# First two groups of x of each attention block: load, statistics, root and rows issued in the stage ahead of the block

### What does this kernel compute?

```python
def reference(x, ...):                       # x: 4 x 2048 x 256, f32
    xn = _layernorm(x, axis=-1)
    s = _L0_attn_ref(xn, ...)                # per sequence of 2048 rows: Q, K, V = layer_norm(xn @ W + b);
                                             # tanh features, softmax weights over the sequence, linear attention,
                                             # a 5-tap grouped convolution, layer_norm, an MLP 256-1024-256, residual
    g = _silu(_L0_ffn_ref(xn, ...))          # layer_norm, causal attention over the 4, projection, residual,
                                             # layer_norm, top-2 of 16 experts (256-512-256), weighted sum, residual
    return x + s * g

def _layernorm(x, eps=1e-05):
    m = jnp.mean(x, axis=-1, keepdims=True)
    v = jnp.var(x, axis=-1, keepdims=True)
    return (x - m) / jnp.sqrt(v + eps)
```

### What does the change do?

The tiles that a block's opening needs (`xa`, `xstats`, `xmv`, `xnorm`, `xnb`) and their semaphores are allocated once, ahead of the front, in place of once per attention block. Four new functions hold the opening. For the first block they are called at the end of the front's streams, ahead of the routing stage; for the second block they are woven into the experts' streams from chunk 40 on, with the rows at the end of ACT's stream. Both attention blocks lose their opening.

```diff
+        xa_both = sb("xa", [P, 2, GROUP, E])
+        xa = [xa_both[:, p] for p in range(2)]
+        xstats = sb("xstats", [P, GROUP, 6])
+        xmv = [sb(f"xmv{p}", [P, GROUP, 2]) for p in range(2)]
+        xnorm = [sb(f"xnorm{p}", [P, 4, GROUP]) for p in range(2)]
+        xnb = sb("xnb", [P, BT, E])
...
+        def open_load(sp, b, g):
+            sp.dma_start(xa[g][:], x_groups[:, b * GROUPS + g]).then_inc(ax_in[g], 16)
+
+        def open_stats(dve, b, n):
+            g, k = n // GROUP, n % GROUP
+            if k == 0:
+                dve.wait_ge(ax_in[g], b * 32 + 16)
+            if b * BT + n >= 1:
+                dve.wait_ge(ax_mv, b * BT + n)
+            dve.bn_stats(xstats[:, k], xa[g][:, k]).then_inc(ax_stats, 1)
+            dve.wait_ge(ax_stats, b * BT + n + 1)
+            dve.bn_aggr(xmv[g][:, k], xstats[:, k]).then_inc(ax_mv, 1)
+
+        def open_roots(pool, b):
+            pool.wait_ge(ax_mv, b * BT + GROUP)
+            step = Chain(pool, ax_norm, b * 4 * GROUPS)
+            step.also(pool.tensor_scalar(xnorm[0][:, 3], xmv[0][:, :, 0], -1.0, None, ALU.mult))
+            step(pool.tensor_scalar(xnorm[0][:, 2], xmv[0][:, :, 1], EPS, None, ALU.add))
+            step(pool.tensor_tensor(xnorm[0][:, 0], xnorm[0][:, 2], neg_half[:, 0:GROUP], ALU.pow))
+            step(pool.tensor_tensor(xnorm[0][:, 1], xnorm[0][:, 3], xnorm[0][:, 0], ALU.mult))
+
+        def open_rows(act, b):
+            act.wait_ge(ax_norm, b * 4 * GROUPS + 4)
+            for k in range(GROUP):
+                act.activation(xnb[:, k], xa[0][:, k], ACT.Identity,
+                               bias=xnorm[0][:, 1, k:k + 1], scale=xnorm[0][:, 0, k:k + 1]).then_inc(axn_made, 1)
...
 # front
                     turns(sp, BT, 4, turn, 5)
+                    for g in range(2):
+                        open_load(sp, 0, g)
                     for q in (*ln2_out, *after_out):
...
                     turns(pool, BT, 3, turn, 5)
+                    open_roots(pool, 0)
...
                     turns(act, BT, 4, turn, 6)
+                    open_rows(act, 0)
...
                     turns(dve, BT, 4, turn, 6)
+                    for n in range(2 * GROUP):
+                        open_stats(dve, 0, n)
...
 # attention block
                         if b == first:
-                            for i in range(OPEN, LAG):
-                                opening(b, i)
                             for i in range(FIRST_STEPS):
...
-                        load_x(first, 0)
-                        load_x(first, 1)
                         if scatters:
...
 # experts
+            OPEN_AT = N_CHUNKS // 2
...
                         sp.dma_start(rows_in[p][:], chunk_of(buf_d, i)).then_inc(rows_loaded[p], 16)
+                        if OPEN_AT <= i < OPEN_AT + 2:
+                            open_load(sp, 2, i - OPEN_AT)
...
+                    open_rows(act, 2)
...
                         send(i)
+                        if i == OPEN_AT + 4 * GROUP:
+                            open_roots(pool, 2)
...
                             result_out(i - 1)
+                        if 0 <= i - OPEN_AT - GROUP < 2 * GROUP:
+                            open_stats(dve, 2, i - OPEN_AT - GROUP)
```

More of the change, by code:

```diff
@@ L184, in build @@
         gv_row, bv_row, ga_row = sb("gv_row", [P, E]), sb("bv_row", [P, E]), sb("ga_row", [P, E])
+        xa_both = sb("xa", [P, 2, GROUP, E])
[4 more added lines that the diff above has]
+        xnb = sb("xnb", [P, BT, E])
+        ax_in = [sem("ax_in0"), sem("ax_in1")]
+        ax_stats, ax_mv, ax_norm, axn_made = sem("ax_stats"), sem("ax_mv"), sem("ax_norm"), sem("axn_made")
+        x_groups = a["x"].rearrange("(g i p) e -> p g i e", i=GROUP, p=P)
+        def open_load(sp, b, g):
[21 more added lines that the diff above has]
+                               bias=xnorm[0][:, 1, k:k + 1], scale=xnorm[0][:, 0, k:k + 1]).then_inc(axn_made, 1)
         front_only = ExitStack()
@@ L854, in build @@
         front_only.close()
-        ax_in = [sem("ax_in0"), sem("ax_in1")]
-        ax_stats, ax_mv, ax_norm, axn_made = sem("ax_stats"), sem("ax_mv"), sem("ax_norm"), sem("axn_made")
         xt_done, xt_high, xt_made = sem("xt_done"), sem("xt_high"), sem("xt_made")
@@ L903, in mine @@
                     return sb(f"{name}_{first}", shape, dt, mem)
-                xa_both = mine("xa", [P, 2, GROUP, E])
-                xa = [xa_both[:, p] for p in range(2)]
                 alpha_t = xa_both[0:H].rearrange("h a i e -> h (a i e)")
[L909 to L912, removed]
                 gel_s = [mine(f"gel_{w}", [P, MLP // P, PAIR * P], F32R) for w in ("hi", "lo")]
@@ L1010, in _ @@
                     def _(sp):
-                        x_groups = a["x"].rearrange("(g i p) e -> p g i e", i=GROUP, p=P)
                         def load_x(b, g):
```

### What did one profiled run look like?

One profiled execution on the slowest core, in us unless ns is written; L12 is line 12 of the kernel. 1 busy time (PEld: TensorE's weight loads), 2 busy tenths in 40 slices (PEclk: granted clock), 3 DMA queues, 4 the chain that ended last, 5 costly groups with the idle time before them and its releaser, 6 DMA issues. The chain is left out here.

```text
span 2035.2 us, 37234 instructions
## 1 busy us (share of the span) xinstructions
PE 1805.6 (89%) x12776; PEld 1615.9 (79%) x12776; DVE 1370.6 (67%) x3573; ACT 818.9 (40%) x1945; POOL 961.6 (47%) x1500
## 2 busy tenths in 40 slices
PE   2699998299999998996999999999868999998998
PEld 1477776275898867995999999999856699975998
DVE  2698885653566535553777777777558488795786
ACT  1466664164233453231333333333247233472432
POOL 4466663066456465552656566566333133340431
PEclk7799998599999999998999999999979999999999
DMA  4454432123434123233333333332136012362121
GB/s 113 176 179 173 173 137 71 44 69 109 144 122 138 61 87 138 95 131 101 95 124 119 106 116 121 100 118 72 53 110 205 25 53 79 100 186 63 53 72 56
DMA packets 163510, 218.29 MB, mean 107 GB/s; under 512 B 22874, under 2 KB 144931, under 8 KB 161294
## 3 DMA queue, kind: packets, MB, share of 16 engines
q1 hardware_dynamic: 140574, 166.61, 25.5%
q0 software_dynamic: 18464, 49.49, 6.9%
q10 hardware_dynamic: 4304, 0.02, 0.1%
HBM read 114.94 MB, written 107.22 MB: 109 GB/s over the span
## 5 line engine op out<-in xcount | busy, mean ns | idle before, releaser
L1804 POOL DMA_INDIRECT picked_d<-h,home x160 | 162.7, 1017 | 193.1 <-DVE h L1849 158.6
L1731 ACT ACTIVATE hid<-bank 128x512 f32<-128x512 f32 x160 | 95.6, 597 | 333.7 <-PE bank L130 333.7
L128 PE MATMUL bank<-rows_hi,up_hi 128*128 128x256 f32 x640 | 189.0, 295 | 10.0 <-POOL up_lo L1798 7.7
L130 PE MATMUL bank<-rows_hi,up_lo 128*128 128x256 f32 x640 | 182.4, 285 | 0.0
L129 PE MATMUL bank<-rows_lo,up_hi 128*128 128x256 f32 x640 | 182.3, 285 | 0.0
L130 PE MATMUL bank<-down_hi,hid_lo 128*128 128x256 f32 x640 | 181.1, 283 | 0.0
L128 PE MATMUL bank<-down_hi,hid_hi 128*128 128x256 f32 x640 | 181.1, 283 | 0.0
L129 PE MATMUL bank<-down_lo,hid_hi 128*128 128x256 f32 x640 | 181.1, 283 | 0.0
L1138 POOL DMA_INDIRECT buf_d<-lt,to_row x128 | 134.2, 1048 | 85.5 <-POOL lt L1134 41.7
L1437 PE MATMUL bank<-wconv,knt 128*128 128x128 f32 x1280 | 154.5, 276 | 0.0
L1863 DVE TENSOR_TENSOR hid_lo<-hid,hid_hi 128x512 fp32r<-128x512 f32 x160 | 113.2, 715 | 56.5 <-ACT hid_hi L1731 53.2
(11 more groups left out here) (307 smaller groups left out, 5581.3 us busy)
## 6 DMA issues: line engine op xcount, KB each, us to landing
buf_d<-zeros SPq DMA_DIRECT2D x16, 1360.0 KB, 7.1
rows_in<-buf_d SPq DMA_DIRECT2D x80, 272.0 KB, 2.8
lt<-ln_d SPq DMA_DIRECT2D x128, 128.0 KB, 2.2
picked_d<-nothing SPq DMA_DIRECT2D x32, 512.0 KB, 3.3
job_picked<-picked_d SPq DMA_DIRECT2D x64, 256.0 KB, 2.9
x<-in_x SPq DMA_DIRECT2D x16, 512.0 KB, 4.3
after_d<-after SPq DMA_DIRECT2D x16, 512.0 KB, 2.9
ln_d<-ln SPq DMA_DIRECT2D x16, 512.0 KB, 2.9
```

The source lines that it names most:

```text
L128: pe.matmul(dst, hi, mhi, start=start and i == 0, stop=False)
L130: mm = pe.matmul(dst, lo, mhi, start=False, stop=end)
L1731: act.activation(dst[:, 2 * half:2 * half + 2].rearrange("p f c -> p (f c)"), bank[half][:], ACT.Gelu_apprx_tanh).then_inc(e_hid, 1)
L1804: pool.indirect_dma_start(picked_d, bass.IndirectOffsetOnAxis(home[i % TAG_RING][:, r:r + 1], axis=0), h2[p][:, r], None, bounds_check=PIC ...
```

### How fast was the old version?

| | before |
| --- | --- |
| time, median of 3 runs | 2038.44 us (2034.1 to 2043.3) |
| profiled execution | 2036.94 us, span 2035.2 us |
| PE busy | 1805.6 us (89% of the span) |
| DVE busy | 1370.6 us (67%) |
| POOL busy | 961.6 us (47%) |
| ACT busy | 818.9 us (40%) |

### Faster or slower?

The kernel now needs 0.72% less time.

| | before | after |
| --- | --- | --- |
| time, median of 7 runs each | 2038.44 us (2034.1 to 2043.4) | 2024.56 us (2018.1 to 2032.7) |
| ratio, 95% interval | | 0.9928 (0.9908 to 0.9947) |
| profiled execution | 2036.94 us, span 2035.2 | 2030.76 us, span 2029.0 |
| PE busy | 1805.6 us (89%) | 1812.5 us (89%) |
| DVE busy | 1370.6 us (67%) | 1375.7 us (68%) |

The ratio puts the gain at 14.7 us, with 10.8 to 18.8 as its interval.

What follows compares the result with a forecast made beforehand. TensorE's idle time at both attention blocks' heads was taken as the removable loss: 18.6 us gained, less 5 us paid back in the front, the experts nearly free, net 13.6 us, giving 2025 us, range 2017 to 2033.

Steps and rivals of the forecast that it cites:

- Heads: At the start of both attention blocks: TensorE's idle time shrinks by about 9.3 us each, 18.6 us together.
- Front: At the front's end: load only behind the last store, front ends near 366.4 us instead of 361.3, 5 us paid back.
- Experts: In the experts: eight statistics of some 0.6 us fit VectorE's 1.07 us wait per chunk, so the second opening is nearly free.
- Net and time: Whole kernel: 18.6 us gained less 5 us paid back, net 13.6 us, forecast 2025 us.
- The four terms: Two block heads gaining about 9.3 us each, the front paying back 5 us, the experts nearly free.
- The way to end slower: In the experts: TensorE waits in eight chunks, its clock falls, 25 us lost, about 2050 us; slower by over 0.5%: chance 0.03.
- The likelier misses: At the front's end and in the first loop: a longer front tail, or the lead not kept; no size given.

### Why was the prediction right, and where it was not?

The main cause of the measured 0.72% is TensorE's idle time at the head of both attention blocks. Taking the opening (load, statistics, roots and rows of the first groups) out of the blocks shortened the way from the end of routing to the first split tile's low part from 11.66 to 1.89 us, and the way from the experts' last result to the second block's first low part from 20.23 to 11.09 us: 18.9 us in all. Part of it is paid back: 4.87 us at the front's end and 2.68 us in the experts.

- **Heads: the idle head of each attention block was forecast to lose 9.3 us, 18.6 together.** They lost 9.77 and 9.14 us. With only the second block's opening moved the kernel took 2031.4 us, and with only the first block's 2031.6, against 2038.65 before. So each half is worth something by itself, and the two add up.
- **Front: 5 us were to be paid back, since the load can go out only behind the front's last store and the chain behind it then ends last.** It was 4.87 us. The load went out at 354.41 us, the rows ended on ScalarE at 366.08, and the routing that waits for every engine started at 366.39 in place of 361.58. The forecast's mechanism holds: with the load put ahead of all of the front's transfers, the stretch from the last logits to routing grew by only 2.0 us over the kernel before, though the front as a whole then ran later and routing started at 370.24.
- **Experts: the second opening was called "nearly free" there, since VectorE waits 1.07 us for TensorE before a chunk's result and a statistic takes some 0.6 us. This step failed.** The experts lost 2.68 us, in two steps of 1.34 us. The slack was read from an ordinary chunk; every fifth chunk is not one, since GpSimd then splits the next expert's weights. A statistic just ahead of that pushed VectorE's subtractions into GpSimd's operations: two of them, 0.69 and 0.95 us before, took 4.73 us. What VectorE does behind them came late, and at each of the two places TensorE waited 1.08 us for the low part of a later chunk's rows. With the statistics kept out of those chunks the stretch fell from 64.60 us back to 61.92, where it was 61.91 before the change. The Trainium skill states in "SBUF — State Buffer", section "Who interferes with whom", that a VectorE instruction with two SBUF inputs contends with a GpSimd instruction that reads SBUF, and that the order of issue decides who blocks. On the contention the traces agree: the two held subtractions ended 0.56 us behind GpSimd's cast and 0.54 us behind its subtraction, and one that ended before the cast took 0.69 us. On the order they agree only in part, as the first of the two was held although it started 0.31 us ahead of the cast.
- **Net and time: 13.6 us and 2025 us were forecast.** The four terms as the traces have them give 11.4 us, the measured ratio 14.7 us (10.8 to 18.8), the median 2024.56 us. The forecast lies between the two. That the median meets it so closely is in part luck: by the four terms it would be 2027 us, the missed 2.68 us are smaller than what one can tell from the times, and the 3.3 us between terms and ratio are not put down to any stage. The profiled pair shows 6.2 us, mainly because in its execution of after a stretch from batch 2 to batch 3 ran at a granted clock of 0.94 in place of 1.00 and took 141.6 us in place of 134.4 with the same instructions; with only one of the two openings moved the stretch took 135.8 and 136.4 us, between the two.
- **The way to end slower** (TensorE waiting in eight chunks, with its clock falling) occurred in part: it waited in two chunks, and the granted clock stayed at 1.00 there.
- **The likelier misses** (a longer end of the front, or a first attention loop that doesn't keep the lead) did not occur: from the last logits to the experts' second result it took 619.2 us in place of 626.7, so that the 4.9 us net of the first opening were kept.

### What carries over to other kernels?

When all engines wait for each other between two stages, look at the chain of loads and small operations at the head of the second one, and move it as far ahead as its inputs allow; its worth is the idle time of the engine that sets the pace, less what the stage ahead grows by. At the end of a stage such a chain is hidden only in part (9.8 us gained, 4.9 paid); in the middle of one it can be hidden whole, as the run with the statistics kept away from GpSimd's splits shows (61.92 us for ten chunks, against 61.91 without any). Before weaving work into a busy loop, read the slack of VectorE from the tightest turn, where GpSimd also works on SBUF, not from a usual one.

### What did the runs show of the hardware that was not expected?

A VectorE operation of 0.6 us, with a wait of 1.07 us in each chunk to take it, still cost 1.34 us of TensorE's time where it pushed VectorE's subtractions into GpSimd's operations; the same operation elsewhere in the loop cost nothing (61.92 us against 61.91 for ten chunks). A held subtraction ended 0.53 to 0.56 us after the GpSimd operation that it met, however long that was (0.95 and 1.94 us in all for a cast, 2.77 and 2.87 us for a subtraction, 0.69 us where it met none). And the granted clock of one and the same stretch of code differed between executions (1.00, 0.96 and 0.94 over 134.4, 136.4 and 141.6 us), so that a pair of traces can show less than half of the gain that the medians show (6.2 against 14.7 us).
